# K and V loads spread over a pair, a pair's end cut into pieces on VectorE, and a 1024-wide norm in the tail of an attention and quantised FFN layer

### What does this kernel compute?

```python
xn = layernorm(x)
c  = xn_heads - mean_over_tokens(xn_heads)
a  = softmax(c @ c^T) @ xn_heads            # per head, all 8192 tokens, no scale
x  = x + a
h  = relu(q(q(layernorm(x), 4, 3) @ q(w1, 4, 3)^T + q(b1, 4, 3), 5, 10))   # 4096 wide
y  = q(q(h, 4, 3) @ q(w2, 4, 3)^T + q(b2, 4, 3), 5, 10)
x  = x + dropout_mask * y / 0.8
```

### Which lines change?

Loads: V of the next pair is issued at phase 12 of a pair instead of right behind K (K at phase 1); in stage 0 the V stores and the reload of V are placed among the weight pieces; the second w2 buffer is filled at phase 27. A pair's end is cut in pieces, at phases 1 to 5, the reciprocal in two halves, and FFN units that have ended go ahead of each piece. The subtraction of the FFN's layer norm in stages 1 to 3 goes to GpSimd; its two ScalarE functions come four key tiles earlier (22 instead of 26) and VectorE's part a phase earlier. In the tail TensorE adds the last pair's sum and square itself, out of the residual, and VectorE alone (with ScalarE's absolute values) makes the norm in four pieces 1024 wide.

```diff
-            if NP <= n + 1 < NPAIR:
-                load_kv(n + 1)
+            if n + 1 == NP:
+                load_k(NP)
+                load_v(NP)
...
             if s == 0:
                 for j in range(p * 8 + 2, min(p * 8 + 10, 64)):
                     load_wpiece(j)
+                    if j % 8 == 3 and p < 7:
+                        store_v(p)
+                    if j % 8 == 6 and p == 4:
+                        sp.dma_start(out=t["vb"][0], in_=t["Vd"][7]).then_inc(S["l_v0"], 16)
                 continue
             if p == 0:
+                load_k(n + 1)
...
             for i in range(NPH):
+                if n + 1 < NPAIR and i == 1 and p:
+                    load_k(n + 1)
+                if n + 1 < NPAIR and i == 12:
+                    load_v(n + 1)
+                if p == 0 and i == 27:
+                    load_w2(s - 1, 1)
+                    load_mask(s - 1, 1)
...
+    def ln2_subtract(s):                       # GpSimd, at phase 9 of pair 0
+        g.wait_ge(S["auxev"], AUX["sum", s, 0] + 1)
+        for ch in range(NP):
+            if ch >= 2:
+                g.wait_ge(S["xq"], s * NP + ch - 1)
+            g.tensor_tensor(t["ta"][ch % 2], t["resid"][s % 2][:, ch * SW:(ch + 1) * SW], t["m2"], ALU.subtract
+                            ).then_inc(S["sub"], 1)
...
             for i in range(NPH):
-                if i == 1 and n:
-                    evacuate(n - 1)
-                if i == 3 and n:
-                    normalise(n - 1)
+                if s:
+                    for fs, u in ffn_units_after(n * NPH + i):
+                        if u < NU1:
+                            hidden(fs, u)
+                        else:
+                            output(fs, u - NU1)
+                if n:
+                    if i == 1:
+                        evacuate(n - 1)
+                    if i == 2:
+                        total(n - 1)
+                    if i in (3, 4):
+                        invert(i - 3)
+                    if i == 5:
+                        normalise(n - 1)
...
-                if s and p == 0 and kt == 26:
+                if s and p == 0 and kt == 22:
                     ln2_rstd(s - 1)
...
+    te.matmul(t["aux"][a % 2], t["onesf"], t["accs"], start=True, stop=False)
+    te.matmul(t["aux"][(a + 1) % 2], t["onesf"], t["accq"], start=True, stop=False)
+    te.wait_ge(S["resid"], NPAIR)
+    te.matmul(t["aux"][a % 2], t["onesf"], t["resid"][(NS - 1) % 2][:, (NP - 1) * SW:NP * SW], start=False, stop=True)
+    te.wait_ge(S["square"], 1)
+    te.matmul(t["aux"][(a + 1) % 2], t["onesf"], t["den"], start=False, stop=True).then_inc(S["lnsum"], 1)
...
+    for c in range(2):                         # VectorE in the tail, 1024 wide
+        centred(c)
+    v.wait_ge(S["rstd2"], fs + 1)
+    for c in range(2):
+        scaled(c)
+    for c in range(NP // 2):
+        normed(c)
+        if c + 2 < NP // 2:
+            centred(c + 2)
+            scaled(c + 2)
```

More of the change, by code:

```diff
@@ L153, in store_v, with load_k @@
         sp.dma_start(out=t["Vd"][p], in_=t["vres"][p]).then_inc(S[f"s_v{p % 2}"], 16)
-    def load_kv(n):
+    def load_k(n):
         if n == NP:
@@ L163, in load_kv, with load_v @@
         sp.dma_start(out=t["kb"][n % 2], in_=t["Kd"][n % NP]).then_inc(S[f"l_k{n % 2}"], 16)
+    def load_v(n):
         sp.wait_ge(S["av"], (n - 1) * NPH)
@@ L221, in sync_program @@
                     load_w1(s - 1, u)
-                for u in range(W2R):
-                    load_w2(s - 1, u)
-                    load_mask(s - 1, u)
+                load_w2(s - 1, 0)
+                load_mask(s - 1, 0)
             for i in range(NPH):
+                if n + 1 < NPAIR and i == 1 and p:
[5 more added lines that the diff above has]
+                    load_mask(s - 1, 1)
                 for fs, u in units_ending(n * NPH + i):
@@ L297, in gpsimd_program @@
                 for i in range(NPH):
+                    if p == 0 and i == 9:
+                        ln2_subtract(s - 1)
                     for fs, u in ffn_units_after(n * NPH + i):
@@ L300, in gpsimd_program @@
                             store_y(fs, u - NU1)
[L301 to L307, removed]
     for u in range(NU2):
@@ L380, in evacuate, with total, invert @@
         v.tensor_copy(t["den"], t["sm"]).then_inc(S["ev_sm"], 1)
+    def total(n):
+        v.wait_ge(S["ev_sm"], n + 1)
+        for c in range(0, 128, 32):
+            k = own(v.tensor_copy(t["den2"][c:c + 32], t["den"][c ^ 32:(c ^ 32) + 32]))
+        done(k)
+        done(own(v.tensor_tensor(t["den"], t["den"], t["den2"], ALU.add)))
+    def invert(h):
+        cols = slice(h * SW // 2, (h + 1) * SW // 2)
+        return own(v.reciprocal(t["den"][:, cols], t["den"][:, cols]))
     def normalise(n):
@@ L389, in normalise @@
         v.wait_ge(S["ev_nd"], n + 1)
[L390 to L395, removed]
+        done(own.n)
         done(own(v.tensor_tensor(t["num"], t["num"], t["den"], ALU.mult)))
@@ L414, in ln2 @@
     def ln2(s):
-        r = t["resid"][s % 2]
         v.wait_ge(S["rstd2"], s + 1)
@@ L422, in ln2 @@
             cols = slice(ch * SW, (ch + 1) * SW)
-            done(own(v.tensor_tensor(x, r[:, cols], t["m2"], ALU.subtract)))
+            v.wait_ge(S["sub"], s * NP + ch + 1)
             done(own(v.tensor_tensor(x, x, t["r2"], ALU.mult)))
@@ L481, in vector_program @@
                     ln2_stats(s - 1)
-                if s and p == 0 and i == 13:
+                if s and p == 0 and i == 12:
                     ln2(s - 1)
[L484 to L489, removed]
     evacuate(NPAIR - 1)
+    total(NPAIR - 1)
+    invert(0)
+    invert(1)
     normalise(NPAIR - 1)
+    v.wait_ge(S["resid"], NPAIR)
+    last = t["resid"][(NS - 1) % 2][:, (NP - 1) * SW:NP * SW]
+    v.tensor_tensor(t["den"], last, last, ALU.mult).then_inc(S["square"], 1)
     ln2_stats(NS - 1)
     fs = NS - 1
[L497 to L502, removed]
+    r = t["resid"][fs % 2]
     def rounded(x, y, z, out, k, c):
@@ L506, in rounded, with wide, both, centred @@
         return v.scalar_tensor_tensor(out, y, k * c, z, ALU.max, ALU.subtract)
[L508 to L517, removed]
+    def wide(x):
+        return x.rearrange("p (c q) -> p c q", c=2, q=SW)
+    def both(x):
+        return x.unsqueeze(1).to_broadcast([128, 2, SW])
+    def centred(c):
+        if c >= 2:
+            v.wait_ge(S["xq"], fs * NP + 2 * (c - 1))
+        own(v.tensor_tensor(wide(t["thw"][c % 2]), wide(r[:, c * 2 * SW:(c + 1) * 2 * SW]), both(t["m2"]), ALU.subtract))
+    def scaled(c):
+        x = wide(t["thw"][c % 2])
+        done(own.n)
+        v.tensor_tensor(x, x, both(t["r2"]), ALU.mult).then_inc(S["t_x"], 1)
+    def normed(c):
+        b = c % 2
+        v.wait_ge(S["t_x"], c + 1)
+        v.wait_ge(S["t_ax"], c + 1)
+        rounded(t["thw"][b], t["tyw"][b], t["tzw"][b], t["xq"][:, c * 2 * SW:(c + 1) * 2 * SW], R4_K, R4_C
+                ).then_inc(S["xq"], 2)
+    for c in range(2):
[8 more added lines that the diff above has]
+            scaled(c + 2)
     def hidden11(u):
@@ L591, in scalar_program @@
     a0 = AUX[fs, 0]
[L592 to L597, removed]
+    for c in range(NP // 2):
+        a.wait_ge(S["t_x"], c + 1)
+        if c >= 2:
+            a.wait_ge(S["xq"], fs * NP + 2 * (c - 1))
+        a.activation(t["tyw"][c % 2], t["thw"][c % 2], AF.Abs, scale=R4_K).then_inc(S["t_ax"], 1)
     def relu(u):
@@ L758, in tensor_program @@
     values(NPAIR - 1, NPH - 1)
-    ln2_sums(NS - 1)
+    a = AUX["sum", NS - 1, 0]
+    te.wait_ge(S["acc"], 2 * (NPAIR - 1))
+    te.wait_ge(S["auxev"], a)
+    te.matmul(t["aux"][a % 2], t["onesf"], t["accs"], start=True, stop=False)
[4 more added lines that the diff above has]
+    te.matmul(t["aux"][(a + 1) % 2], t["onesf"], t["den"], start=False, stop=True).then_inc(S["lnsum"], 1)
     for u in range(NU):
@@ L822, in build_program @@
             for name in ("th", "ty", "tz"):
-                t[name] = two(name, [128, SW], F32, NT, own)
+                t[name + "w"] = two(name, [128, 2 * SW], F32, NT // 2, own)
+                t[name] = [x[:, h * SW:(h + 1) * SW] for x in t[name + "w"] for h in range(2)]
         t["kb"] = [sb("kb0", [128, T], BF16)]
@@ L875, in build_program @@
                  "wq", "masked", "yout",
-                 "t_d", "t_x", "t_ax", "t_z", "t_q", "t_y", "t_ao"]
+                 "sub", "square", "t_x", "t_ax", "t_z", "t_q", "t_y", "t_ao"]
         for i in range(2):
```

### What did one profiled run look like?

The page is one execution under the profiler, slowest core; times in us unless marked ns, Lnnn a source line. Parts: engine busy times, 40 slices in busy tenths (PEclk is TensorE's granted clock), DMA queues, the critical chain, the costliest instruction groups (busy, mean ns, idle before and its releaser), DMA issues.

```text
span 2358.3 us, 54641 instructions; the slowest of 8 cores (2345.5 to 2358.3 us)
## 1 busy us (share of the span) xinstructions
PE 2090.7 (89%) x19472; PEld 632.8 (27%) x19472; DVE 1418.5 (60%) x1903; ACT 2102.8 (89%) x2257; POOL 240.4 (10%) x266
## 2 busy tenths in 40 slices
PE   1278999898789999999999999999899999998496
PEld 1222333232222222222222222222222222222133
DVE  6767888887686665233676665222777663223783
ACT  3489999999999999999989999999899999998371
POOL 3411111111100000000000000000000000000200
PEclk9999999999999999999999999999999999999698
DMA  8956555566623321333343332333243333322134
GB/s 278 324 167 206 184 182 178 178 184 206 193 95 113 107 85 65 108 118 126 118 126 113 109 109 101 112 110 103 91 120 115 110 99 122 108 72 69 44 111 132
DMA packets 62132, 311.86 MB, mean 132 GB/s; under 512 B 8112, under 2 KB 12208, under 8 KB 47536
## 3 DMA queue, kind: packets, MB, share of 16 engines
q1 hardware_dynamic: 53424, 281.10, 37.9%
q0 software_dynamic: 8448, 27.27, 3.0%
HBM read 249.61 MB, written 58.72 MB: 131 GB/s over the span
## 4 chain that ended last, share of the span: by engine, by line
PE 44%; ACT 26%; DVE 12%; issue 8%; DMA 8%; ACTq 1%; DVEq 0%; POOL 0%; SPq 0%; POOLq 0%
ACT e L586 25%; PE aux L733 14%; PE sc L658 14%; PE nd L692 12%; PE sm L701 5%; DMA w1t<-w1q 4%; DMA xb<-x_tok 2%; DVE tz L505 1%; DVE st L341 1%; DVE den L395 1%; DVE tc L328 1%; DVE ta L424 1%; DVE tb L322 1%; DVE xq L329 1%; DVE ta L423 1%
## 5 line engine op out<-in xcount | busy, mean ns | idle before, releaser
L586 ACT ACTIVATE e<-sc 128x1024 bf16<-128x1024 f32 x2048 | 1970.4, 1021 | 71.8 <-PE sc L658 51.7
L658 PE MATMUL sc<-kb 64*128 64x512 bf16 x4096 | 803.1, 387 | 67.3 <-ACT e L586 51.4
L692 PE MATMUL nd<-e,vb 128*32 128x512 bf16 x6400 | 495.7, 386 | 1.1 <-ACT e L586 1.0
L658 PEld LDWEIGHTS sc<-kb 64*128 64x128 bf16 x4096 | 205.3, 92 | 864.0 <-issue 863.8
L701 PE MATMUL sm<-e,ones 128*32 128x512 bf16 x4096 | 401.5, 382 | 0.0
L733 PE MATMUL aux<-xq,w1t 128*128 128x512 bf16 x1024 | 296.1, 388 | 55.8 <-DVE xq L506 22.5
L733 PE MATMUL aux<-hq,w2t 128*128 128x512 bf16 x1024 | 285.7, 383 | 3.1 <-DVE hq L506 1.4
L379 DVE COPY num<-nd 128x512 f32<-128x512 f32 x32 | 22.1, 692 | 267.2 <-PE sm L701 267.2
L452 DVE TENSOR_SCALAR ta<-aux,b2q 128x512 f32<-128x512 f32 x24 | 18.0, 749 | 237.5 <-PE aux L733 237.3
L692 PEld LDWEIGHTS nd<-e,vb 128*32 128x32 bf16 x6400 | 97.0, 94 | 183.9 <-issue 183.9
L701 PEld LDWEIGHTS sm<-e,ones 128*32 128x32 bf16 x4096 | 111.2, 97 | 118.0 <-issue 10.8
(11 more groups left out here) (84 smaller groups left out, 1420.1 us busy)
## 6 DMA issues: line engine op xcount, KB each, us to landing
vb<-Vd SPq DMA_DIRECT2D x25, 2048.0 KB, 13.9
kb<-Kd SPq DMA_DIRECT2D x24, 2048.0 KB, 10.3
xb<-x_tok SPq DMA_DIRECT2D x16, 2048.0 KB, 11.2
wl<-w_piece SPq DMA_DIRECT2D x64, 512.0 KB, 4.2
w1t<-w1q SPq DMA_DIRECT2D x128, 256.0 KB, 2.7
w2t<-w2q SPq DMA_DIRECT2D x32, 1024.0 KB, 6.3
Kd<-kb SPq DMA_DIRECT2D x8, 2048.0 KB, 9.7
Vd<-vall SPq DMA_DIRECT2D x7, 2048.0 KB, 15.5
```

The lines of the kernel that those rows point to most:

```text
L586: a.activation(t["e"][k % NE], t["sc"][k % 2], AF.Exp, bias=t["shift"], scale=1.0).then_inc(S["exp"], 1)
L658: ins = te.matmul(t["sc"][k % 2][:, h * SW:(h + 1) * SW], kb[rows, kt * 128:(kt + 1) * 128], kb[rows, s * SW:(s + 1) * SW], start=True, st ...
L692: te.matmul(t["nd"][c:c + 32, :], vb[:, kt * 128 + c:kt * 128 + c + 32], e[:, h * SW:(h + 1) * SW], start=(kt == 0), stop=(kt == NKT - 1), ...
```

### How long did it take before?

| what | value |
|---|---|
| median of the timed runs | 2364.4 us |
| the profiled execution: its time, its span | 2359.81 us, 2358.3 us |
| PE, ACT, DVE, POOL busy | 89%, 89%, 60%, 10% |
| chain that ended last, by engine | PE 44%, ACT 26%, DVE 12%, issue 8%, DMA 8% |
| ACT exponents L586 | 1970.4 us busy, x2048, 71.8 us idle before them |
| PE busy from 800 to 1400 us, and from 1400 to 2000 us | 588.13 us, 580.00 us |
| V load, K load, w1 load: median us from issue to landing | 13.9, 10.3, 2.7 |
| DVE reciprocal of a pair's sums L395, 128x512 | 3353 ns |
| DVE scalar_tensor_tensor, 128x1024 (L322) and 128x512 (L506) | 1279 ns, 693 ns |
| POOL's sum, square and sum of the last pair (L273, L274, L276) | 1.26, 1.01, 1.27 us |
| granted PE clock, 2000 to 2200 us and 2200 to 2359 us | 0.95, 0.89 |

### What was expected?

TensorE was taken to set the pace in stages 1 to 3, ScalarE close behind. Gains of 19 + 4 + 6.7 + 2, about 32 us off 2364.4, were taken as 28: 2336 us, 2314 to 2358 in 8 cases of 10.

### Faster or slower?

New time over old: 0.9956, so close to no change.

The kernel after took 2355.2 us (median of 7 runs) against 2364.4 us: a ratio of 0.9956, 95% interval 0.9937 to 0.9976. The forecast was 2336 us; about a third of the 28 us came. Three of the seven runs of the kernel before were in a slower state, over 2520 us; the ratios, and all stretches and rows, are of fast runs. The profiled execution took 2349.0 us, its span 2347.5 us.

What follows compares the result with a forecast made beforehand.

Steps and rivals of the forecast that it cites:

- waits that turn into others: Whole kernel: waits that go partly turn into other waits, so of about 32 us summed only 28 were taken.
- stage 0 as 2 us of gain: Stage 0: may give 2 us where weight pieces came late.
- The w1 loads: Stages 1 to 3: w1 shares queues with one 2 MB load instead of two; most of TensorE's 10.5 us goes.
- VectorE's pair end: Stages 1 to 3: FFN units pass between the pieces of a pair's end; 5 of 7.3 us go.
- The norm in stages 1 to 3: Quantised norm starts about 4 us earlier in each of three stages; 6 of TensorE's 11.2 us waits go.
- a share of 4 for the clock: Stages 1 to 3: some 4 us more, as the granted clock falls less.
- GpSimd holding VectorE: Stages' norm, strongest way to slower: eight subtractions per stage each hold VectorE 1.1 us, 26 us in all; kernel about 2380.
- The tail: After the last residual: 3.7 us from GpSimd's sums leaving, 3 us from the norm as 16 VectorE instructions.

### Why the forecast had the right sign and a gain three times too large

The forecast of 28 us was made up of 23 in stages 1 to 3, 6.7 in the tail and 2 in stage 0, about 32 in all, less something for waits that turn into others.

The main cause of what was measured: in stage 0 the change moved the 2 MB stores of V out of the gap between two pairs into the run of weight pieces, and that lengthened the stage from 480.7 to 501.5 us. With the stores (and a reload of V that was moved with them) put back and all else changed, the stage took 483.3 us and the kernel 2328.3 us, 0.9853 of the kernel before; with them moved and all else as before, the stage took 504.6 us. Without this the change would have won about 35 us (0.0147 of 2364.4), more than the 28 forecast; with it, it won about 10.

**The step that failed: stage 0 as 2 us of gain.** The forecast gave stage 0 a gain of 2 us where weight pieces came late, and no cost. VectorE's waits for those pieces did fall, from 14.6 to 6.0 us on the profiled cores, but they held nobody up: with the V stores put back they were 20.6 us, and the stage was 18.2 us shorter all the same (at 483.3 us still not shorter than the 480.7 before). The forecast did not ask what the V stores would meet at their new place. They meet the store of a quantised piece, which then landed in 10.7 to 12.4 us instead of some 4 and with two buffers held VectorE; VectorE held the keys, these TensorE, and TensorE the exponents, which were the limit in stage 0 (ScalarE busy 59.8 us of 60 before, 54.7 after). The trace of before had what was needed: pieces every 5 us with a store of 4.3 to 4.9 us each (medians), and a gap of 22 us at the pair's boundary in which the V store's 14.4 us cost nothing. That the damage grows with the delay is seen between cores: on one core of the kernel after, where VectorE waited at most 5.1 us for a piece's store, TensorE waited 8.1 us for keys in stage 0 and the stage took 487.8 us; on another, with waits up to 7.7 us, it waited 22.9 us and the stage took 506.7. The exponents' waits for scores are the whole of it: less these waits stage 0 is 478.3 to 479.0 us long on every core of the kernel after, and 477.4 to 478.0 on those of the kernel before.

The Trainium skill, in "DMA: Bandwidth & Descriptors", section "Queues, rings and completion order", says that a DMA engine takes turns between its queues by whole packets. The trace agrees with turns by packet, if its records are what the Trainium skill calls packets: from 348 to 351 us, with both stores under way (issued at 342.5 and 342.6), the two queues began nearly the same number of packets in each us, but a packet was 16 KB of V or 4 KB of the piece, so the piece's store got about a fifth of the bytes. Packets begun in each us, counted in the trace:

```
us                 345  346  347  348  349  350  351  352  353
V store, 16 KB      13   23   15   17   24   14   20    1    1
piece stores, 4 KB   0    0    7   15   23   14    4   38   24
```

All but one of the piece packets from 352 us on are those of the next piece. Over these us the median 4 KB packet of the piece took 159 ns, a 16 KB packet 678 ns. Turns by packet are only a part of the delay: the 64 packets of this piece began over 4.7 us, against 1.0 and 1.4 for the quiet pieces before and behind, but the first of them also began 5.0 us after the issue instead of 2.5, and the landing came 1.9 us after the last packet's end instead of 0.4. What made its start and its landing late is not shown.

**The w1 loads: of 10.5 us about half counted twice.** TensorE waited 10.5 us for w1 loads and 7.3 for VectorE's FFN buffers, and the forecast had most of the first go because V no longer competes with w1, and 5 us of the second by other means. Both went, but V's place was not what did it: with V loaded right behind K again and all else changed, w1 loads again took 10 to 17 us and stages 1 to 3 kept their lengths within 0.6 us. The row for w1 was in part a second name for VectorE's wait: a matmul that waits for two things is put down to the later one. On the profiled core the two rows add up to 17.8 us, but on six of the eight cores to 12.6 to 13.1, mostly under VectorE's name. With the pair's end in one stretch and the loads as in the kernel after, VectorE's row was 12.0 us and w1's none, so the moves of K and V may have taken the 5 us that were w1's own on the profiled core.

**VectorE's pair end: right mechanism, size 5 us forecast, 20 us measured, 13 of them given back.** The forecast counted 5 us because FFN units pass between the pieces of a pair's end. With the end in one stretch again and all else changed, the 21 pairs of stages 1 to 3 that are not the first of a stage took 1347.2 us instead of 1326.7: 20.5 us, with 12 us of TensorE's waits for an FFN buffer back on the profiled core (the kernel before took 1343.1). But the residual of a stage's last pair now comes after an output unit of the FFN, and in pair 0 of stages 2 and 3 TensorE waited 5.0 and 4.7 us for GpSimd's sums. With the end whole these two pairs took 65.1 and 65.7 us instead of 71.9 and 72.2, 13.3 us less. The forecast put this cost at nothing.

**The norm in stages 1 to 3: its waits went as forecast, its share of the time is not shown.** Forecast were 6 us, from a norm that starts earlier, and a share of 4 for the clock. The 11.2 us of waits fell to 0.3. With the pair's end whole, pair 0 of the three stages took 194.1 us together instead of the 214.7 of the kernel before; but the loads at a stage's start were changed too, and the norm's move was not run by itself. The forecast had all three waits fall where pair 0 passes into pair 1; in the trace of before the norm's do, but of the 17.8 us for w1 and VectorE only 3.1; the rest come in pairs 2 to 4. What was feared, GpSimd holding VectorE, is real but small: its subtraction stretched one VectorE instruction in six of a stage's eight chunks from 0.69 to 1.57 us, and the quantised norm still came in time.

**The tail: 6.7 us forecast, 8.1 measured,** as reasoned. The forecast had 3.7 us for GpSimd's sums, which leave the chain (its three instructions add up to 3.5), and 3 for the norm in wide instructions. On the profiled cores the stretch from the last residual to the end of the sums fell from 7.9 to 3.9 us, and from there to the matmul from which TensorE runs on from 26.6 to 22.7. An instruction on 1024 columns took 1.23 us, near the 1.28 that the forecast took.

**Luck.** Stages 1 to 3 gave 23.3 us where the forecast had 19 and 4 for the clock, but by terms that missed both ways: part of the w1 term was counted twice, the pair's end gave three to four times its term, and the wait for the sums took 13.3 us back.

### What carries over to other kernels?

Before a large transfer is moved, list what runs at its new place and who waits for the landing of each of those transfers; a gap in which a slow transfer costs nothing is worth keeping. Two waits with one matmul behind them can be one wait under two names: look at the same rows on other cores before both are added up. When an in-order engine gets its work cut in pieces, follow the last piece to whoever needs it, here the sums in the next stage's first pair.

### What did the runs show of the hardware?

In stage 0 of the kernel after, the seven 256 KB stores that were issued within 0.1 us of a 2 MB store in another queue landed in 10.7 to 12.4 us, the large ones in 11.8 to 13.1; the six pieces stored in quiet between the third and the fourth of them landed in 3.8 to 5.3. A 128x512 f32 VectorE instruction took 1.57 us beside a GpSimd subtraction, 0.69 without. Each of TensorE's waits of 3.3 to 4.6 us in stage 0 of the kernel after went with a stretch at the lower of the clock's two levels, from within the wait or right behind it: a granted clock of 0.94 to 0.97 over the 60 us around them. The kernel before, without such waits from 340 to 520 us, showed 1.00 there.
